# An exponent bounded on ScalarE ahead of its exponential, instead of a clip on VectorE behind it

**Trace summary.** One profiled execution on the slowest core, in us unless ns is written; L12 is line 12 of the kernel. 1 busy time (PEld: TensorE's weight loads), 2 busy tenths in 40 slices (PEclk: granted clock), 3 DMA queues, 4 the chain that ended last, 5 costly groups with the idle time before them and its releaser, 6 DMA issues.

```text
span 1502.7 us, 25659 instructions
## 1 busy us (share of the span) xinstructions
PE 1404.5 (93%) x7898; PEld 954.1 (63%) x7899; DVE 765.9 (51%) x2369; ACT 643.6 (43%) x1286; POOL 464.4 (31%) x505
## 2 busy tenths in 40 slices
PE   7999998999999999999978999998999999799994
PEld 6888887666676676667634555555555565466663
DVE  5466666400000010000356788887879787556554
ACT  1343433312212211222355665756475656454553
POOL 5436523220000000002156342433434121127655
PEclk9999999999999999999999999999999999899998
DMA  6401101434423422423011310101012012225331
GB/s 233 107 19 48 35 28 39 152 112 134 128 87 113 149 87 91 166 92 102 15 50 33 130 43 30 43 29 44 29 43 71 1 54 103 85 57 169 90 89 39
DMA packets 74288, 119.04 MB, mean 79 GB/s; under 512 B 10114, under 2 KB 56945, under 8 KB 73042
## 3 DMA queue, kind: packets, MB, share of 16 engines
q1 hardware_dynamic: 58754, 81.14, 17.4%
q0 software_dynamic: 15440, 36.73, 7.4%
HBM read 81.91 MB, written 41.07 MB: 82 GB/s over the span
## 4 chain that ended last, share of the span: by engine, by line
PE 75%; DVE 11%; issue 6%; ACT 5%; DMA 1%; POOL 1%; SPq 1%; DVEq 0%; ACTq 0%; POOLq 0%
PE banks L1612 15%; PE banks L1601 14%; PE banks L1400 5%; PE banks L525 4%; PE banks L1689 4%; PE banks L1703 4%; PE banks L1435 4%; PE banks L1459 4%; PE banks L1412 3%; PE banks L542 2%; PE banks L583 2%; PE banks L593 2%; PE banks L551 2%; PE banks L1468 1%; PE banks L1501 1%
## 5 line engine op out<-in xcount | busy, mean ns | idle before, releaser
L1612 PE MATMUL banks<-lin_w_area,all_big 128*128 128x256 f32 x1024 | 225.7, 381 | 2.4 <-ACT all_big L1905 1.1
L1601 PE MATMUL banks<-lin_xT_area,lin_w_area 128*128 128x512 f32 x512 | 223.6, 594 | 2.6 <-ACT lin_xT_area L1914 1.5
L1905 ACT ACTIVATE all_big<-banks,all_b1T 128x512 f32<-128x512 f32 x128 | 87.7, 687 | 319.9 <-PE banks L1601 319.8
L1612 PEld LDWEIGHTS banks<-lin_w_area,all_big 128*128 128x128 f32 x1024 | 193.7, 190 | 32.2 <-issue 5.6
L1601 PEld LDWEIGHTS banks<-lin_xT_area,lin_w_area 128*128 128x128 f32 x512 | 97.0, 190 | 117.4 <-issue 92.7
L1766 ACT ACTIVATE lin_w_area<-banks,all_f_shift,all_f_scale 128x512 f32<-128x512 f32 x128 | 99.8, 779 | 142.3 <-PE banks L1400 140.9
L2310 DVE TENSOR_TENSOR lin_y_area<-banks,lin_b_area 128x256 f32<-128x256 f32 x64 | 27.2, 425 | 195.7 <-PE banks L1612 195.7
L1326 POOL DMA_DIRECT2D out_moe<-lin_y_area x16 | 12.3, 768 | 367.4 <-issue 367.4
L2064 DVE TENSOR_TENSOR lin_w_area<-lin_w_area 128x512 f32<-128x512 f32 x128 | 113.3, 885 | 9.8 <-ACT lin_w_area L1768 6.4
L1412 PEld LDWEIGHTS banks<-lin_w_area 64*128 64x128 f32 x512 | 40.9, 186 | 120.6 <-issue 93.4
L2306 DVE COPY lin_xT_area<-banks 128x512 f32<-128x512 f32 x15 | 10.4, 692 | 202.9 <-PE banks L1590 202.9
(11 more groups left out here) (348 smaller groups left out, 2550.0 us busy)
## 6 DMA issues: line engine op xcount, KB each, us to landing
lin_w_area<-in_L_ffn_W_dram SPq DMA_DIRECT2D x32, 1024.0 KB, 7.4
rows_moe<-lin_w_area SPq DMA_DIRECT2D x8, 1024.0 KB, 12.4
lin_x_area<-rows_moe SPq DMA_DIRECT2D x16, 512.0 KB, 9.2
out_moe<-lin_y_area POOLq DMA_DIRECT2D x16, 512.0 KB, 8.6
lin_xn<-rows_moe SPq DMA_DIRECT2D x39, 128.0 KB, 2.2
all_big<-in_L_ffn_expert_w_dram SPq DMA_DIRECT2D x8, 512.0 KB, 7.6
lin_y_area<-all_h SPq DMA_DIRECT2D x8, 512.0 KB, 3.4
lin_late_area<-in_L_ffn_expert_w_dram SPq DMA_DIRECT2D x8, 512.0 KB, 6.0
```

The costliest lines, as they stand in the source:

```text
L1601: ins = pe.matmul(H_BANKS[n % 2], W1[q][:, k, n * P:(n + 1) * P], mxT[q][:, k, :], start=k == 0, stop=k == DC - 1)
L1612: ins = pe.matmul(Y_BANKS[t % 2][:, 0:D], hT[q][:, k, t * P:(t + 1) * P], W2[q][:, k, :], start=k == 0, stop=k == HC - 1)
L1905: act.activation(hT[q][:, n, :], H_BANKS[n % 2], ACT.Gelu, bias=c.b1T[:, bass.ds(e * HC + n, 1)])\
```

**Old kernel.**

- time, median of 3: 1503.68 us (1501.98 to 1505.98)
- the profiled execution: 1504.3 us
- its span: 1502.7 us
- PE busy: 1404.5 us (93%)
- DVE busy: 765.9 us (51%)
- ACT busy: 643.6 us (43%)
- POOL busy: 464.4 us (31%)
- chain that ended last: PE 75%, DVE 11%, issue 6%, ACT 5%

**Task.**

```python
proj = jnp.einsum('bhtd,rhdm->rbhtm', zn, omega)
inv_sqrt_m = 1.0 / math.sqrt(M)
poly = proj ** 2 * inv_sqrt_m
s = quad_nodes.reshape(R, 1, 1, 1, 1)
sqrt_2s = jnp.sqrt(2.0 * jnp.maximum(quad_nodes, 0.0)).reshape(R, 1, 1, 1, 1)
exp_arg = jnp.clip(proj * sqrt_2s - s, -20.0, 20.0)
prf = jnp.exp(exp_arg) * inv_sqrt_m
sqw = jnp.sqrt(jnp.maximum(quad_weights, 0.0)).reshape(R, 1, 1, 1, 1)
fused = poly * prf * sqw
...
# then causal linear attention: (q_feat @ k_feat.T, masked) @ v, over its row sums
```

**Patch.** With a = proj * sqrt_2s - s, the kernel before computed exp(a) and clipped it from both sides. Now ScalarE reads the bank with Relu and gets r = max(20 - a, 0); a second instruction, from memory to memory, computes exp(20 - r), which is exp(min(a, 20)). The square stands between the two in ScalarE's queue. VectorE's product takes the lower bound into itself: max(e, lower) * square. TensorE's wait for the bank is now for the Relu and the square. The sign of the scale and the shift change in the constants.

```diff
-EXP_LO, EXP_HI = 2.061153622438558e-09, 485165195.4097903
+EXP_LO, ARG_HI = 2.061153622438558e-09, 20.0
...
-            f = 1.0 if dst is c.f_scale else 1.0 / FEAT ** 0.5
+            f = -1.0 if dst is c.f_scale else 1.0 / FEAT ** 0.5
...
-                                   c.nodes[g * 32:(g + 1) * 32, g % 2:g % 2 + 1], -1.0, None, ALU.mult))
+                                   c.nodes[g * 32:(g + 1) * 32, g % 2:g % 2 + 1], ARG_HI, None, ALU.add))
+        step(dve.memset(c.f_top[:], ARG_HI))
...
-    AHEAD = {"ex_ready": 1, "pr2_ready": 1, "feat_ready": RING, "a_made": RING, "a_masked": 2,
+    AHEAD = {"bounded": 1, "pr2_ready": 1, "feat_ready": RING, "a_made": RING, "a_masked": 2,
...
-            pe.wait_ge(s["ex_ready"], freed(j, u))
+            pe.wait_ge(s["bounded"], freed(j, u))
             pe.wait_ge(s["pr2_ready"], freed(j, u))
...
-            act.activation(ex[u % RING][:], F_BANK, ACT.Exp, scale=c.f_scale[:], bias=c.f_shift[:])\
+            act.activation(ex[u % RING][:], F_BANK, ACT.Relu, scale=c.f_scale[:], bias=c.f_shift[:])\
+                .then_inc(s["bounded"], 1)
+            act.activation(pr2[u % RING][:], F_BANK, ACT.Square, scale=c.f_weight[:])\
+                .then_inc(s["pr2_ready"], 1)
+            act.wait_ge(s["bounded"], made(j, u, "bounded"))
+            act.activation(ex[u % RING][:], ex[u % RING][:], ACT.Exp, scale=-1.0, bias=c.f_top[:])\
                 .then_inc(s["ex_ready"], 1)
-            act.activation(pr2[u % RING][:], F_BANK, ACT.Square, scale=c.f_weight[:]).then_inc(s["pr2_ready"], 1)
...
             dve.wait_ge(s["ex_ready"], made(j, u, "ex_ready"))
-            dve.tensor_scalar(ex[u % RING][:], ex[u % RING][:], EXP_LO, EXP_HI, ALU.max, ALU.min)\
-                .then_inc(s["clipped"], 1)
-            dve.wait_ge(s["clipped"], made(j, u))
             dve.wait_ge(s["pr2_ready"], made(j, u, "pr2_ready"))
             dve.wait_ge(s["a_made"], freed(j, u))
-            dve.tensor_tensor(feat[u % RING][:], ex[u % RING][:], pr2[u % RING][:], ALU.mult)\
+            dve.scalar_tensor_tensor(feat[u % RING][:], ex[u % RING][:], EXP_LO, pr2[u % RING][:], ALU.max, ALU.mult)\
                 .then_inc(s["feat_ready"], 1)
```

More of the change, by code:

```diff
@@ L1047, in middle @@
             "logits_ready nbest_ready prob_ready took_ready r_made slots_ready kept rows_sent "
-            "f_made ex_ready pr2_ready clipped feat_ready a_made a_crossed a_masked av_made").split()
+            "f_made bounded ex_ready pr2_ready feat_ready a_made a_crossed a_masked av_made").split()
     s = {n: sem(n) for n in SEMS}
@@ L1718, in tensor @@
         ranks(PAIRS - 2)
-        pe.wait_ge(s["ex_ready"], PAIRS * UNITS + AHEAD["ex_ready"])
+        pe.wait_ge(s["bounded"], PAIRS * UNITS + AHEAD["bounded"])
         pe.wait_ge(s["pr2_ready"], PAIRS * UNITS + AHEAD["pr2_ready"])
@@ L1895, in pair @@
                     copy_logits(j - 1)
-        for name in ("ex_ready", "pr2_ready", "rows_sent"):
+        for name in ("bounded", "pr2_ready", "rows_sent"):
             act.sem_inc(s[name], AHEAD[name])
@@ L2436, in lm_tower @@
         c.nodes, c.qw = sb("nodes", [P, 2]), sb("qw", [P, 2])
-        c.f_scale, c.f_shift, c.f_weight = (sb(n, [P, 1]) for n in ("f_scale", "f_shift", "f_weight"))
+        c.f_scale, c.f_shift, c.f_weight, c.f_top = (sb(n, [P, 1]) for n in ("f_scale", "f_shift", "f_weight", "f_top"))
         c.b1T = sb("b1T", [P, EXP * HID0 // P])
```

**Forecast.** The prediction took TensorE to bound the linear attention. From 1503.7 us it took off 5 for VectorE's relief and added 10.5 for ScalarE's load, about 1509 us, with a range of 1492 to 1521 us.

**Effect.** Change in run time: -0.49%.

The changed kernel takes 1498.58 us (median of 5, 1495.08 to 1498.65) beside 1504.11 us for the kernel before (1501.98 to 1509.30). The ratio is 0.9951 with a 95% interval of 0.9935 to 0.9967, so it is 0.5% faster: 5.5 us by the medians, 7.4 us by the ratio. The forecast was 0.35% slower; the time lies inside the stated range.

A forecast was written before the change was run, and what follows sets the result against it.

The forecast's parts named there:

- the credit for VectorE's relief: Linear attention, TensorE's waits for the mask (22.5 us) and the product (27.2 us): losing the clip gives back 5 us.
- The bound that was read too tightly: Linear attention's middle 400 us: PE is idle only about 22 us, so relief elsewhere returns at most part of that.
- ScalarE's cost at the pair ends: Where each pair's norms and copies crowd, ACT paces PE: 1.5 us in each of seven stretches, 10.5 us.
- The price of about 0.7 us for the new exponential: ScalarE's added exponential from memory, priced between Exp/Relu (779 ns) and the square (682 ns); ACT gains about 90 us.
- the 20.9 us of load in 20 us: Crowded stretch, 885 to 905 us: ACT's 16.67 us busy plus six exponentials of 0.7 us, 4.2 us.
- The other side that the prediction gave: Exponential fits ScalarE's small gaps, VectorE's shorter queue removes some 12 us of scores' waits: about 1492 us; faster 0.27.

**Why the prediction was wrong.**

**The measured cause.** The change is two opposite changes of about equal size, and the one taken for small is the larger. The changed kernel is 0.5% faster than the one before (ratio 0.9951). The clip removed alone, with ScalarE left as it was, gives 1477.57 us, about 26 us less than before. ScalarE's third instruction alone, with the clip kept, gives 1526.13 us, about 20 us more. The gain of the two together, 0.5% or 5.5 to 7.4 us, is the difference.

**The step that failed: the credit for VectorE's relief.** The prediction credited 5 us, as the part on the path of two waits of TensorE, one for the mask (22.5 us) and one for the features' product (27.2 us), both taken as mostly hidden. The relief alone is worth 26 us by the clock. Most of it came from TensorE's own waits: the one for the mask fell by 11.7 us, and two that the prediction had not in view went, one of the value projection for the routing's last small instruction (4.2 us) and one of the routing's first matmuls (2.5 us). In the kernel before, from 750 to 1295 us:

```profile
PE banks L1412 <- DVE lin_x_area L2071: 22.5, 33, 4.5
...
PE banks L1468 <- DVE lin_slot_i L380: 4.2, 4, 1.1
...
PE banks L361 <- DVE lin_late_area L2116: 2.5, 4, 0.7
```

In the kernel with the relief alone the first is 10.8 us and the others are gone. The wait for the product is one of TensorE's weight load, which overlaps with matmuls, and it was no measure of the path: in that kernel, 26 us faster, it grew from 27.2 to 41.4 us.

Where the time came back is read from the start times of the units (a unit is two heads of one sequence; there are 16 in each of eight pairs of sequences). From the first unit to the last the relief alone gives back 22.1 us: 8.6 us in the stretches with the routing bookkeeping, 3.7 behind the output projection, 9.1 at the crowded pair ends and 0.8 in the first 20 units. Another 2.6 us come between the last unit and the next stage's first Gelu (23.4 to 20.8 us).

**Why the routing stretches were worth so much.** The mean of 568 ns per clip hid two kinds of clip. Half took at most 419 ns (the median), but 21 of 128 took more than 0.5 us and up to 1.86, and 15 products took more than 0.8 us and up to 2.89 instead of 0.69. All of these ran beside an instruction of GpSimd. The routing stretches have the two additions of the expert outputs: at 986.7 us the clip and product of a pair's unit 7 took 4.77 us together while these two ran. Behind them in VectorE's queue stood the biases, the sum of squares, a mask, the next unit's clip and product, and ten small instructions of routing, and TensorE's value projection waited for the last of these, idle for 1.05 us. The chain of waits of the kernel before, in order of time, shows it:

```profile
991.92 0.78 DVE lin_late_area L2116 x2
992.70 1.12 DVE lin_ss L2129
993.83 0.60 DVE lin_x_area L2071
994.42 0.34 DVE lin_w_area L2059
...
997.03 0.18 DVE lin_slot_i L380
997.22 0.12 issue
997.34 2.85 PE banks L1468 x12
```

After the change the same stretch of the chain is TensorE alone, and it passes 2.0 to 2.1 us faster in each of four pairs:

```profile
995.89 0.35 PE banks L361 x2
996.24 0.22 PE banks L362 x2
996.46 0.94 PE banks L1401 x2
...
999.04 3.00 PE banks L1469 x13
```

Putting the clip back for that one unit of each pair, 8 of 128 clips, cost 8.3 us, more than the whole gain. Putting it back for five units of the crowded stretch, 40 clips, cost about 1 us by the clock and 5 in the one trace. With GpSimd's additions cut to 8 of 256 columns the eight clips cost nothing (1492.69 us with, 1493.50 without). So a clip was dear where it met, or pushed the product into, a GpSimd addition ahead of work that TensorE waits for. A long product alone was not enough: with the relief alone the products of unit 7 still took 1.45 to 1.49 us in five pairs, and the routing stretches were as short as in the changed kernel (98.20 and 98.21 us). The Trainium skill says in "SBUF — State Buffer", section "Who interferes with whom", that VectorE and GpSimd share one pair of SBUF ports, that a VectorE instruction with two SBUF inputs contends with a GpSimd instruction that reads SBUF, that one in a two-port mode contends with GpSimd, and that the later one blocks until the first is done. The trace agrees in the main: the clip of 986.73 us ended at 988.59, some 0.3 us after the addition's end at 988.30, and the product of 988.62 ended at 991.50, 0.55 us after the second addition. Both ends come sooner after the addition than the 0.42 and 0.69 us that clip and product take alone.

The stretches behind the output projection have the same picture with another GpSimd instruction, the scaling of queries and keys by their lengths, at unit 12 of the pair. In the kernel before, clip and product took 3.93 us there; with the relief alone the product took 1.89:

```profile
1011.72 1.63 DVE L2059 TENSOR_SCALAR lin_w_area<-lin_w_area 128x512 f32<-128x512 f32 x1
1013.38 2.30 DVE L2064 TENSOR_TENSOR lin_w_area<-lin_w_area 128x512 f32<-128x512 f32 x1
...
1011.13 4.00 POOL L1264 TENSOR_TENSOR lin_late_area<-lin_late_area,lin_rn 128x1024 f32<-128x1024 f32 x2 [7.13 <-DVEq L2141]
```

That this makes the 3.7 us of those stretches is likely but not shown: no run put the clip back at unit 12.

**The bound that was read too tightly.** The prediction held that only about 22 us of TensorE's middle 400 us are idle and that no more than part of them can come back. With the relief alone TensorE is idle for 4.5 us in those 400, and in the whole linear attention, from its first unit to its last, for 19.6 us instead of 37.5. PE's busy time as the profile counts it is no floor either: it fell by 4.2 us in that stretch, and by 9 us in the whole run, although the matmuls are the same.

**The step that held in part: ScalarE's cost at the pair ends.** The price of about 0.7 us for the new exponential was right (724 ns). The charge of 10.5 us for seven crowded stretches agrees with what was measured on top of the relief: there the exponential lengthens the six stretches behind the first 20 units from 125.01 to 135.05 us, 10.0 us, and the one before them by 0.9. Added to the kernel with the clip, it lengthens the six by 4.7 us only (134.09 to 138.75), so the close number is in part luck. Of the working, the 20.9 us of load in 20 us give 0.9 us a stretch and not the 1.5 charged, and five units start in those 20 us, not six. ScalarE is busy 19.19 of 20 us in one of them, and the chain of the changed kernel is ScalarE's for most of it:

```profile
963.23 0.96 ACT lin_w_area L1819 x2
964.19 0.27 ACT lin_x_area L1779
964.46 0.67 ACT lin_w_area L1767
...
969.25 1.14 ACT lin_xn L1788 x3
...
970.72 0.64 ACT lin_xn L1788
```

What the sum left out is that a part of these same stretches had hung on VectorE. Its relief alone gives back 9.1 us in the six, and both changes together leave them 1.0 us longer than before. The sum also left out the start of the stage: on top of the relief the exponential costs 4.4 us in the first 20 units (79.81 to 84.24 us). The whole load is worth about 20 us by the clock, not 10.5. The other side that the prediction gave, about 1492 us with the exponential free and 12 us from VectorE, missed both sizes as well.

**The price of the third instruction.** The Trainium skill states in "ScalarE: Activation LUTs", section "What ACT_TABLE_LOAD costs", that every function runs at one element per cycle, and that a per-partition bias or scale adds about 93 ns each; by its figures, 186 + 0.833 x 512 + 93, the exponential with one such operand would take an estimated 706 ns. The trace has 724 ns. With two such operands, for which these figures give an estimated 799 ns, Relu and Exp take 780 ns alike.

What stays open: only the 8.6 us of the routing stretches are shown by experiment to come from the meeting with GpSimd's additions; why the relief alone gives 9.1 us at the pair ends was not isolated. By the units' start times the load costs 20.3 us with the clip present and 14.5 with it gone, each in one trace. The clip then stands behind the new exponential, but which wait makes the 5.8 us was not isolated. How the additions slow the first pairs is open too.

**What to carry to other kernels.**

When a change moves work between two engines, price the relief and the load each by itself, stretch by stretch, before netting them; here they were 26 and 20 us, and the net 5.5 to 7.4. Idle time of an engine that can overlap its waits with other work, as the weight load's here, does not measure what a relief is worth. Where a group's mean lies well above its median, look in the timeline for what ran beside the long ones: the clips of eight units of 128 were worth 8.3 us here, those of forty others 1 to 5. Taking the clip off VectorE, with its lower bound in an instruction that must run anyway, was worth 26 us here; buying its upper bound with a third ScalarE pass gave back some three quarters of that.

**What the runs showed of the hardware.**

- A VectorE clip of 128x512 from memory to memory takes 0.42 us alone and up to 1.86 us beside a GpSimd addition that reads memory; a product of two such operands takes 0.69 us alone and up to 2.89. In the kernel before, GpSimd's two additions took 2.35 to 2.37 us each. Where the product had started first, the second addition took longer too: 2.47 to 2.59 us in five pairs of the changed kernel.
- A product that starts just before the second addition (992.44 against 992.97 us) takes 0.78 us, one that starts 0.17 us after it takes 2.73. A clip of 0.67 us decided between the two.
- The maximum folded into the product costs nothing that shows: the fused instruction has a median of 692 ns, the plain product 693.
